# Row-wise inversion products, joint router weights and a down projection in three rounded products

### What is the reference?

```python
router_logits = jnp.einsum('bsh,he->bse', x, Wr)
probs = jax.nn.softmax(router_logits.astype(jnp.float32), axis=-1)
topk_w, topk_idx = jax.lax.top_k(probs, K)
topk_w = topk_w / jnp.sum(topk_w, axis=-1, keepdims=True)
...
g = jnp.einsum('bsh,ehi->besi', x, Wg)      # 8 experts, 256 -> 176
u = jnp.einsum('bsh,ehi->besi', x, Wu)
h = jax.nn.silu(g) * u
y = jnp.einsum('besi,eih->besh', h, Wd)     # 8 x 176 -> 256
out = jnp.einsum('bse,besh->bsh', combine.astype(x.dtype), y)
```

### What does the change do?

1. The products of the last two doublings of the inversion read the right operand row by row: X's left block is first copied turned (`XT`), Y is kept turned, and `multiply_rows` replaces `multiply`. GpSimd's part of the last doubling goes to VectorE. Expert steps lie in eight places of two each.
2. Wr's two parts lie side by side, so the router does two matmuls (16 and 8 columns) in place of three of 8, and VectorE adds the halves.
3. Wd is split in f32r high part and rest (ScalarE copies, VectorE subtracts, in the first batch), the turned h likewise: ScalarE writes `hT_hi`, VectorE subtracts it from the PSUM bank to `hT_lo`. Each block's f32 product becomes three f32r products. TensorE's next transposes and the down projection wait for `hT_lo`.
4. VectorE's steps around `take_a`, `add_x`, `layer_norm` and `x2_low` move earlier; `v_prods` and the inversion's products share memory.

```diff
+        def multiply_rows(eng, out4, left, right):
+            k4 = out4.shape
+            return eng.tensor_tensor(out4, left.unsqueeze(2).broadcast_to(k4), right.unsqueeze(1).broadcast_to(k4), ALU.mult)
...
@@ router
-                        last = three(px[0][:, t * E:(t + 1) * E], a, c, wr_hi[:, k, :], wr_lo[:, k, :], k == 0, k == KT - 1)
+                        pe.matmul(px[0][:, 2 * t * E:2 * (t + 1) * E], a, wr_parts[:, k, :, :].rearrange("p j e -> p (j e)"), start=k == 0, stop=False)
+                        last = pe.matmul(px[0][:, 2 * t * E:(2 * t + 1) * E], c, wr_hi[:, k, :], start=False, stop=k == KT - 1)
@@ transposes, down
-                    pe.wait_ge(s["hT_done"], NHT * (TT * m + t) + j)
+                    pe.wait_ge(s["hT_lo_done"], NHT * (TT * m + t) + j)
...
-                pe.wait_ge(s["hT_done"], NHT * (TT * m + t) + j + 1)
+                pe.wait_ge(s["hT_lo_done"], NHT * (TT * m + t) + j + 1)
...
-                    last = pe.matmul(py[:, 0:D], hT[:, at, f - f0, :], wd_all[:, f, :], start=f == 0, stop=f == FT - 1)
+                    last = three(py[:, 0:D], hT_hi[:, at, f - f0, :], hT_lo[:, at, f - f0, :], wd_hi[:, f, :], wd_lo[:, f, :], f == 0, f == FT - 1)
@@ ScalarE, first batch
+                    act.wait_ge(s["ld_wd"], 16)
+                    act.activation(wd_hi[:], wd_raw, ACT.Copy).then_inc(s["wd_hi_done"], 1)
@@ halves_of_8 (VectorE)
+                own_i(dve.tensor_copy(XT8, first))
                 own_i.wait()
                 for k, lo, mid, end in pairs:
-                    own_i(multiply(dve, products[k], A3[:, mid:end, lo:mid], X3[:, lo:mid, lo:mid]))
+                    own_i(multiply_rows(dve, products[k], A3[:, mid:end, lo:mid], XT8[:, k, :, :]))
@@ invert_large (VectorE)
-                for ins in y_products(dve, prod, 0):
-                    own_i(ins)
...
+                own_i(dve.tensor_copy(XT16, X3[:, 0:S, 0:S].rearrange("p j c -> p c j")))
+                own_i.wait()
+                own_i(multiply_rows(dve, left, A3[:, S:C, 0:S], XT16[:, 0:Q, :]))
                 step()
+                own_i(multiply_rows(dve, right, A3[:, S:C, Q:S], XT16[:, Q:S, Q:S]))
...
+                own_i(multiply_rows(dve, top, X3[:, S:S + Q, S:S + Q], YT[:, :, 0:Q]))
+                own_i(multiply_rows(dve, low, X3[:, S + Q:C, S:C], YT))
@@ shift_logits (VectorE)
+                own(dve.tensor_reduce(logits, sums, AX.X, ALU.add))
@@ experts (VectorE)
+                if due(TRANSPOSE_AT, n - 1):
+                    t, j = due(TRANSPOSE_AT, n - 1)
+                    f0, f1 = HT_CHUNKS[j]
+                    k = NHT * t + j
+                    dve.wait_ge(s["hT_hi_done"], NHT * TT * m + k + 1)
+                    turned = ph[:, 0:(f1 - f0) * P].rearrange("p (f n) -> p f n", n=P)
+                    dve.tensor_tensor(hT_lo[:, k % 2, 0:f1 - f0, :], turned, wide(hT_hi[:, k % 2, 0:f1 - f0, :]), ALU.subtract).then_inc(s["hT_lo_done"], 1)
@@ body, end of the first batch (VectorE)
-                    dve.tensor_copy(v_all[:], ss[:, 0:1]).then_inc(s["split_ok"], 1)
+                    dve.wait_ge(s["wd_hi_done"], 1)
+                    dve.tensor_tensor(wd_lo[:], wd_raw, wide(wd_hi[:]), ALU.subtract).then_inc(s["split_ok"], 1)
```

More of the change, by code:

```diff
@@ L53 @@
 HELD = 8
-DVE_PREPARE, DVE_INVERT, DVE_MIX, DVE_OUT = 10, 40, 62, 16
+DVE_PREPARE, DVE_INVERT, DVE_MIX, DVE_OUT = 10, 42, 63, 16
 V_ADDS = HG * (TAPS - 1)
@@ L88, in build @@
         wo_all = sb("wo_all", [P, HG, D])
-        wr_hi, wr_lo = (sb(f"wr_{s}", [P, KT, E], F32R) for s in ("hi", "lo"))
+        wr_parts = sb("wr_parts", [P, KT, 2, E], F32R)
+        wr_hi, wr_lo = (wr_parts[:, :, j, :] for j in range(2))
+        lg2 = sb("lg2", [P, TT, E])
         gu_hi, gu_lo = (sb(f"gu_{s}", [P, KT, E, 2 * I], F32R) for s in ("hi", "lo"))
-        wd_all = sb("wd_all", [P, FT, D])
+        wd_hi, wd_lo = (sb(f"wd_{s}", [P, FT, D], F32R) for s in ("hi", "lo"))
         taps = sb("taps", [P, 3, HG, TAPS])
@@ L103, in build @@
         big = sb("big", [P, 2 * G * C])
-        right1 = sb("right1", [P, 2 * G * C])
-        Y = sb("Y", [P, C * C // 4])
+        right1_and_top = sb("right1_and_top", [P, 3 * G * C])
+        right1, x_top_prod = right1_and_top[:, 0:2 * G * C], right1_and_top[:, 2 * G * C:]
+        v_prods = right1_and_top
+        Y, XT = (sb(n, [P, C * C // 4]) for n in ("Y", "XT"))
         btr = sb("btr", [P, T])
-        v_prods = sb("v_prods", [P, HG * (TAPS - 1) * T])
         flipped = sb("flipped", [P, G * C])
-        x_top_prod = sb("x_top_prod", [P, G * C])
         zb = sb("zb", [P, G * C])
@@ L130, in build @@
         cw = sb("cw", [P, 2, TT, E])
-        sg, uc = (sb(n, [P, HELD, I]) for n in ("sg", "uc"))
+        gated_both = sb("gated_both", [P, 2 * HELD * I])
+        sg, uc = (gated_both[:, j * HELD * I:(j + 1) * HELD * I].rearrange("p (n i) -> p n i", i=I) for j in range(2))
+        wd_raw = gated_both[:, 0:FT * D].rearrange("p (f n) -> p f n", n=D)
         h = sb("h", [P, F])
-        hT = sb("hT", [P, 2, 4, P])
+        hT_hi, hT_lo = (sb(f"hT_{s}", [P, 2, 4, P], F32R) for s in ("hi", "lo"))
         xin = y[:, 0, :].rearrange("p (t n) -> p t n", t=TT)
@@ L216, in build @@
             x2T_ready x2T_hi_done x2T_lo_done lg_ready lm_done exp_done cw_done
-            gu_ready gated h_done hT_ready hT_done y1_done out_ok
-            setup roots_done quarter_done y_top_done pool_y_done pool_x_done dve_0 dve_p dve_i dve_a dve_y pool_a stats_done""".split()
+            gu_ready gated h_done hT_ready hT_hi_done hT_lo_done wd_hi_done y1_done out_ok
+            setup roots_done dve_0 dve_p dve_i dve_a dve_y pool_a stats_done""".split()
         s = {n: sem(n) for n in names}
-        AT_STAGE = [2, 2, 3, 2, 3, 2, 2]
+        AT_STAGE = [2, 2, 2, 2, 2, 2, 2, 2]
         SOLVE = 18
@@ L236, in build @@
         A3, X3 = (m[:].rearrange("p (i j) -> p i j", j=C) for m in (A, X))
-        pool_prod = y[:, 1:3, :].rearrange("p j n -> p (j n)")
         S, Q = C // 2, C // 4
@@ L312, in _ @@
                     load_x(1)
-                    sp.dma_start(wd_all[:], wd.rearrange("e i n -> (e i) n").rearrange("(f p) n -> p f n", p=P)).then_inc(s["ld_wd"], 16)
+                    sp.dma_start(wd_raw, wd.rearrange("e i n -> (e i) n").rearrange("(f p) n -> p f n", p=P)).then_inc(s["ld_wd"], 16)
             load_res(0)
@@ L537, in body @@
                     pe.wait_ge(s["split_ok"], 3)
-                    pe.wait_ge(s["ld_wd"], 16)
                 steps(lambda n: experts(b, n), 0, EARLY)
@@ L663, in experts @@
                     act.wait_ge(s["hT_ready"], NHT * TT * m + k + 1)
-                    act.activation(hT[:, k % 2, 0:f1 - f0, :], ph[:, 0:(f1 - f0) * P].rearrange("p (f n) -> p f n", n=P), ACT.Copy).then_inc(s["hT_done"], 1)
+                    act.activation(hT_hi[:, k % 2, 0:f1 - f0, :], ph[:, 0:(f1 - f0) * P].rearrange("p (f n) -> p f n", n=P), ACT.Copy).then_inc(s["hT_hi_done"], 1)
             def blocks_of_beta(ap):
@@ L727, in mask_p @@
                 pool.tensor_tensor(blocks(pt), blocks(pt), causal[:].unsqueeze(1).broadcast_to((P, G, C)), ALU.mult).then_inc(s["pm_done"], 1)
[L729 to L735, removed]
             def convolve_v(b):
@@ L779, in body @@
                     low_parts(1)
-                invert(b)
                 if first:
@@ L1006, in halves_of_8 @@
                 products = [cube(prod, k * Q ** 3, Q, Q, Q) for k in range(2)]
+                first = X_wide.rearrange("p (k m) -> p k m", k=2)[:, :, 0:Q * C].rearrange("p k (j n) -> p k n j", n=C)[:, :, 0:Q, :]
+                XT8 = XT[:, 0:2 * Q * Q].rearrange("p (k c j) -> p k c j", k=2, j=Q)
+                own_i.wait()
+                own_i(dve.tensor_copy(XT8, first))
                 own_i.wait()
                 for k, lo, mid, end in pairs:
-                    own_i(multiply(dve, products[k], A3[:, mid:end, lo:mid], X3[:, lo:mid, lo:mid]))
+                    own_i(multiply_rows(dve, products[k], A3[:, mid:end, lo:mid], XT8[:, k, :, :]))
                 yield 0
@@ L1012, in halves_of_8 @@
                 for k, lo, mid, end in pairs:
-                    own_i(dve.tensor_reduce(Y3(k, Q), products[k], AX.X, ALU.add))
+                    own_i(dve.tensor_reduce(Y3(k, Q).rearrange("p c i -> p i c"), products[k], AX.X, ALU.add))
                 yield 1
@@ L1016, in halves_of_8 @@
                 for k, lo, mid, end in pairs:
-                    own_i(multiply(dve, products[k], X3[:, mid:end, mid:end], Y3(k, Q)))
+                    own_i(multiply_rows(dve, products[k], X3[:, mid:end, mid:end], Y3(k, Q)))
                 yield 2
@@ L1020, in halves_of_8 @@
                 for k, lo, mid, end in pairs:
[L1021 to L1024, removed]
-                        own_i(ins)
+                    own_i(dve.tensor_reduce(X3[:, mid:end, lo:mid], products[k], AX.X, ALU.add))
                 yield 3
@@ L1029, in invert_large @@
                 own_i.begin(b, own_i.n)
```

(43 more changed lines are left out.)

### Where does the old version spend its time?

The page is one execution under the profiler, slowest core; times in us unless marked ns, Lnnn a source line. Parts: engine busy times, 40 slices in busy tenths (PEclk is TensorE's granted clock), DMA queues, the critical chain, the costliest instruction groups (busy, mean ns, idle before and its releaser), DMA issues.

```text
span 642.5 us, 17267 instructions
## 1 busy us (share of the span) xinstructions
PE 445.0 (69%) x7704; PEld 390.0 (61%) x7704; DVE 420.0 (65%) x882; ACT 213.7 (33%) x486; POOL 108.7 (17%) x70
## 2 busy tenths in 40 slices
PE   3504008734648986959779895959769797789994
PEld 2403006524548875748679774858669686678993
DVE  4695993595886846686977756668979442664123
ACT  1723102530024445413234353412243331235441
POOL 2405560412120204031023021111113000000000
PEclk9957557955758998779969897969879897989998
DMA  5031300010000000110000100100000200001000
GB/s 145 0 122 50 87 0 3 3 42 29 2 1 0 1 5 3 34 35 3 2 0 1 35 5 2 35 2 2 2 1 0 69 4 2 3 1 34 1 1 33
DMA packets 14826, 12.80 MB, mean 20 GB/s; under 512 B 2080, under 2 KB 14752, under 8 KB 14752
## 3 DMA queue, kind: packets, MB, share of 16 engines
q1 hardware_dynamic: 13200, 11.67, 5.9%
q10 hardware_dynamic: 1552, 0.03, 0.1%
HBM read 9.60 MB, written 2.10 MB: 18 GB/s over the span
## 4 chain that ended last, share of the span: by engine, by line
PE 53%; DVE 36%; issue 5%; ACT 3%; DMA 1%; POOL 1%; ACTq 0%; DVEq 0%
PE pa L349 15%; PE py L504 9%; PE pg L341 8%; PE pg L342 7%; PE pg L343 7%; DVE big L249 5%; DVE y L887 3%; PE ph L494 2%; DVE h L1255 2%; PE pa L470 2%; DVE tok L928 1%; DVE flipped L1065 1%; DVE R L933 1%; DVE systems L1112 1%; DMA taps<-in_L_attn_conv_v 1%
## 5 line engine op out<-in xcount | busy, mean ns | idle before, releaser
L341 PE MATMUL pg<-gu_hi,x2T_hi 128*128 128x352 f32 x256 | 101.6, 397 | 16.5 <-ACT uc L656 10.0
L653 ACT ACTIVATE sg<-pg 128x176 f32<-128x176 f32 x128 | 40.6, 317 | 157.1 <-PE pg L343 157.1
L342 PE MATMUL pg<-gu_lo,x2T_hi 128*128 128x352 f32 x256 | 89.9, 351 | 0.0
L343 PE MATMUL pg<-gu_hi,x2T_lo 128*128 128x352 f32 x256 | 89.6, 350 | 0.0
L504 PE MATMUL py<-wd_all,hT 128*128 128x256 f32 x352 | 85.2, 385 | 0.3
L1255 DVE TENSOR_TENSOR h<-sg,uc 128x352 f32<-128x352 f32 x64 | 41.9, 656 | 63.5 <-ACT uc L656 63.3
L504 PEld LDWEIGHTS py<-wd_all,hT 128*128 128x128 f32 x352 | 65.7, 193 | 9.3 <-DVE x L1259 1.8
L341 PEld LDWEIGHTS pg<-gu_hi,x2T_hi 128*128 128x128 f32 x256 | 53.9, 211 | 20.6 <-ACT uc L656 10.9
L656 ACT ACTIVATE uc<-pg,cw 128x176 f32<-128x176 f32 x128 | 51.6, 403 | 10.8 <-DVE cw L1243 10.8
L342 PEld LDWEIGHTS pg<-gu_lo,x2T_hi 128*128 128x128 f32 x256 | 54.4, 213 | 0.6
L349 PE MATMUL pa<-R,flipped 32*32 32x64 f32 x1024 | 19.7, 241 | 50.5 <-DVE flipped L1065 50.5
(11 more groups left out here) (193 smaller groups left out, 855.4 us busy)
## 6 DMA issues: line engine op xcount, KB each, us to landing
y<-in_L_attn_hidden_states SPq DMA_DIRECT2D x8, 512.0 KB, 4.0
out_x<-x SPq DMA_DIRECT2D x4, 512.0 KB, 3.0
h<-in_L_ffn_Wg SPq DMA_DIRECT2D x8, 176.0 KB, 2.5
h<-in_L_ffn_Wu SPq DMA_DIRECT2D x8, 176.0 KB, 2.7
wd_all<-in_L_ffn_Wd SPq DMA_DIRECT2D x1, 1408.0 KB, 7.5
big<-in_L_attn_Wk SPq DMA_DIRECT2D x1, 256.0 KB, 4.7
big<-in_L_attn_Wq SPq DMA_DIRECT2D x1, 256.0 KB, 5.0
big<-in_L_attn_Wv SPq DMA_DIRECT2D x1, 256.0 KB, 5.4
```

Source lines behind the costliest of these rows:

```text
L341: pe.matmul(dst, a_hi, b_hi, start=first, stop=False)
L342: pe.matmul(dst, a_hi, b_lo, start=False, stop=False)
L343: return pe.matmul(dst, a_lo, b_hi, start=False, stop=last)
L653: act.activation(sg[:, n % HELD, :], pg[e % 2][:, 0:I], ACT.Silu)
```

### How long did it take before?

| what | before |
|---|---|
| time, median of 3 (range) | 642.48 us (641.12 to 646.86) |
| profiled execution: own time, span | 644.3 us, 642.5 us |
| busy PE, PEld, DVE, ACT, POOL | 445.0, 390.0, 420.0, 213.7, 108.7 us |
| mean granted TensorE clock | 0.835 |
| chain that ended last | PE 53%, DVE 36%, issue 5%, ACT 3% |
| `py<-wd_all,hT` matmuls (L504), 352 | 85.2 us busy |
| `x2T_lo<-pa,x2T_hi` (DVE L1207), 128x512 | 685 ns each |
| `hT<-ph` (ACT L664), 128x512 | 600 ns each |
| `R<-tok,v_beta` (DVE L933), 1024 contiguous elements, in the first batch | 1.15 us |
| three matmuls a product for the router logits, 8 columns, 96 in all | 28.5 us busy |
| `Y<-big` (DVE L1034), sums of 1024 products | 1222 ns each |

### Faster or slower?

Change in run time: +6.2%.

The changed kernel takes 683.26 us (median of 4 runs, 679.76 to 686.43) against 642.12 us before: a ratio of 1.0624, with a 95% interval of 1.0548 to 1.07. The prediction said 637 us, range 622 to 650. One of the seven runs of the kernel before that belong to the first four experiments (648.96 us) fell in a slower state of the chip and is not counted there.

A forecast was written before the change was run, and what follows sets the result against it. TensorE was to bound the end tiles and last doubling beside experts, VectorE batch 0's doubling. Terms 3.5 + 4.5 + 2 + 3 - 5.4 - 6 - 5 = -3.4, perhaps 2 more gained, gave 637 us, range 622 to 650.

The forecast's parts named there:

- The stall: Down projection: TensorE waits for VectorE's rest of the turned h, 1.5 us a token tile.
- the four last tiles: Token tiles at the end: TensorE stalls 1.5 us a tile, so the four lose 3.5 us net.
- the last doublings of batches 1 to 3: VectorE gains 4 us of rests on 24.3, the stall comes twice: 1.5 us lost in each, 4.5 in all.
- all other stages together: Stages outside the end tiles and the doublings of batches 1 to 3: a loss of 2 us.
- Wd's rest: Before the first experts, writing the low part of Wd adds 3 us.
- The prediction's own rival: Woven-in tiles: VectorE's in-order queue holds rests behind 2.3 us inversion sums, TensorE waits 3 us each, 655 us; slower: 0.22.
- The three products: Down projection: three f32r matmuls take 0.36 us a block against 0.41 for f32, saving 9 us in all.
- batch 0's doubling: Inversion, last doubling of batch 0: reading contiguous elements cuts 21.4 to about 16 us, 5.4 gained.
- the 8x8 level: Inversion: the 8x8 level gains 1.5 us in each batch, 6 in all.
- the router: Router: saves 32 of 96 matmuls, at most 9.5 of 28.5 us busy; half is counted, 5 us.
- moved steps and no GpSimd beside VectorE: Earlier VectorE steps and no GpSimd beside VectorE: perhaps 2 us more gained.

The follow-up runs named there:

- the first four experiments: Edits of the changed kernel: rest left out, 621.65 us; same VectorE work, nobody waiting, 622.91; one VectorE step moved ahead, 661.84; down projection as before, 625.98.

### Why was the prediction wrong?

**The main cause.** The kernel became 41 us slower because TensorE's transposes and down products now wait for the rest of the turned h (its low f32r part), and VectorE writes it at its place in a program that runs in order, behind up to 6 us of work on another batch. With the rest left out, and TensorE waiting for ScalarE's copy alone, the kernel took 621.65 us; with a one-column copy put back at the same 48 places of VectorE's program, and TensorE waiting for it, 670.7 us. With the subtractions there but nobody waiting for them (and they for nobody) it took 622.91 us, so VectorE's load is not the cause. The Trainium skill, "PSUM — Partial Sum Buffer", section "Engine vs sequencer instructions", says that ScalarE, VectorE and GpSimd queues are strict FIFO; this case agrees, with a wait of 6.79 us for a copy of 0.11 us.

**The account.** The terms are differences between the medians of one kernel and the next: row-wise inversion, joint router and moved steps -15.5 us (the full change with the down projection as before took 625.98 us, the kernel before 641.46 beside it); three products in place of one, Wd's split included, -4.3 (621.65 with the rest left out); the new wait on VectorE's queue +49.0 (670.70 with the one-column copy); the length of its subtractions +12.6 (683.26 for the full change). Taken one after the other they must add up, to +41.8; the change measured directly is +41.1. Runs of one kernel lie 2 to 9 us apart, so -4.3 is hardly clear of the spread and the two large terms are. The 49.0 us include what VectorE itself loses where it waits for ScalarE's high part, 11.9 us of its idle time, which no run took apart.

**The stall: right mechanism, wrong places.** The prediction named the wait and sized it at 1.5 us a tile from one tile near the end, where VectorE has little else to do. There it was right: the first chunk's product stood 1.13 us in the tile looked at, and the four last tiles had 5.8 us of such waits where it expected 6. It was also about right in the last doublings of batches 1 to 3, where it expected two stalls of 1.5 us in each and the waits came to 3.7, 3.6 and 3.4 us. But it gave all other stages together a loss of 2 us, and this is the step that failed: they hold about 50 of the 66.6 us that TensorE stood for the rests. In its own terms the down projection was to lose 13 us (3.5 in the last tiles, 4.5 in the doublings, 2 elsewhere, 3 for Wd's rest); it lost 57.3. After a recurrence VectorE does the sums, root, scaling and transpose of the attention's output before it comes to the rest; TensorE stood 7.3 us there in batch 1. The whole stage took 9 us longer: from VectorE's last transpose before that stage to ScalarE's copy of the next batch's products it took 24.6 us (280.53 to 305.08) against 15.3 (284.86 to 300.13). With the VectorE step that holds this rest moved ahead of that work, in every batch, the kernel took 661.84 us, 21.4 us less. I had read the times of VectorE in the inversion and in the last tiles and not in the stage where its program changes batch.

**A second such place.** Before the layer-normed x is turned, TensorE must finish the last chunk of the previous batch, whose rest stands behind the layer norm and two 8x8 products. The changed kernel's chain of waits (start, us, what) shows it in batch 1:

```profile
322.79 1.38 DVE x L1175 x4
324.16 0.18 DVE XT L999
324.35 0.02 issue
324.37 1.29 DVE big L257 x2
325.67 0.48 DVE hT_lo L1246
326.15 0.04 issue
326.19 0.58 PE py L338
326.77 0.21 PE py L339
...
328.48 1.72 PE pa L474 x8
```

TensorE stood 5.4 us before the product at 326.19, and turns x at 328.48, 4.3 us after VectorE finished it at 324.16. Before, x was finished at 316.90 and its first transpose began at 316.95. The rests behind this and other pieces of work stayed in the kernel with the one step moved ahead: TensorE still stood 45.0 us for them, and at 661.84 us it was 40.2 us above the kernel without the rest. How the 40 us divide among those places, and between their place and their length, was not tried.

**The clock.** The forecast had no term for it. A wait of seven microseconds let TensorE's granted clock fall to 0.50, and three transposes and four blocks behind it took 3.4 us in place of 2.15. This cost is inside the new wait's terms and was not measured apart.

**The prediction's own rival.** Its strongest way to a slower kernel (slower had a chance of 0.22) was VectorE's in-order queue holding the rests, with 3 us a tile and 655 us in all. That is what happened, at about three times the price (41 us over the kernel before, where it gives 13). The bound was the longest single instruction ahead of a rest, an inversion sum of 2.3 us. What counts is the whole run of instructions between two places of the program.

**The three products.** They were put at 0.36 us a block against 0.41 for the f32 product. At full clock the matmuls of 256 columns start 0.12 us apart (628.49, 628.61, 628.73), so 0.36 holds. The forecast counted 9 us saved and 3 us for Wd's rest, 6 net; measured were 4.3. TensorE's wait before the first experts was 7.8 us with Wd split and 4.9 us with the down projection as before, so the 3 us for Wd's rest hold too.

**Inversion and router.** Forecast: 5.4 us in batch 0's doubling, 6 in the 8x8 level (1.5 in each batch), 5 in the router, and 2 for moved steps and no GpSimd beside VectorE, 18.4 in all. With the down projection as before, the kernel gained 15.5 us. The total came close, but by other parts. Batch 0's doubling shrank by 5.3 to 5.7 us, as forecast. The 8x8 products gave 0.65 and 0.8 us for each pair where VectorE works alone, but in batch 0, with GpSimd splitting the experts' weights beside it, the level took 9.9 us (67.07 to 76.99) after 10.0 (67.37 to 77.41). The router's matmuls gave little: 24 took 3.8 us in batch 1 before (320.09 to 323.85, the first half at full clock), and 16 took 3.4 us with the down projection as before, all at half clock, 0.21 us apart. VectorE's routing, which no longer runs beside GpSimd, gave more: from its first reduction to the expert weights it took 6.6 us before (325.36 to 331.97) and 4.6 with the down projection as before (319.63 to 324.27), and TensorE's wait for ScalarE's copies behind it fell from 10.0 to 4.1 us in the whole kernel. These lines of the kernel before show GpSimd's product and VectorE beside it and just after it:

```profile
324.73 4.37 POOL L249 TENSOR_TENSOR y<-systems 128x1024 f32<-128x1024 f32 x2 [21.14 <-DVE systems L1021]
...
327.71 1.67 DVE L1228 TENSOR_TENSOR routing<-routing 128x256 f32<-128x256 f32 x1
329.30 0.41 DVE L1229 TENSOR_TENSOR routing<-routing 128x256 f32<-128x256 f32 x1
```

The compare of 128x256 elements took 1.67 us while GpSimd worked, and the next instruction of the same size 0.41 us once it was done. In the last batch, with GpSimd idle, the same compare took 0.42 us.

### What carries over to other kernels?

When a result that one engine made alone gets a second part from another engine, look up what stands ahead of the new instruction in that engine's program at every place where it occurs, not in the quietest one; the sum of that work is the wait, and the length of the instruction is the small part. An engine that is busy for two thirds of the span, as VectorE was, is free for work that nobody waits for, and costly for a step that the busiest engine waits for. Where the work must go there, put it ahead of the other batch's chain: here one step moved gave back 21 of 62 us.

### What did the runs show of the hardware?

- A VectorE product of two operands read along rows took 1.29 us for 1024 f32 elements per partition in two instructions; with the right operand read down columns, 1.94 us.
- VectorE's short instructions slow down beside GpSimd: in the kernel before, a compare of 128x256 took 1.67 us beside GpSimd's 128x1024 product, and 0.42 us in the last batch, where GpSimd was idle.
- With weight loads between them, f32r matmuls of 8 or 16 columns started 0.11 us apart at the upper clock and 0.21 us at the lower; those of 256 columns 0.12 and 0.21 us. From 16 to 256 columns the pace at the upper clock changed by 0.01 us.
- After 7.3 us without a matmul TensorE's granted clock was 0.50 (1.2 GHz), where without that gap it was 1.00 at the same place of the program.
